# Earlier weight blocks, one-pass slot words, regrouped layer products and a separate last pair of slots in a graph and mixture-of-experts kernel

**Profiler page.** The page is one execution under the profiler, slowest core; times in us unless marked ns, Lnnn a source line. Parts: engine busy times, 40 slices in busy tenths (PEclk is TensorE's granted clock), DMA queues, the critical chain, the costliest instruction groups (busy, mean ns, idle before and its releaser), DMA issues.

```text
span 561.6 us, 10545 instructions
## 1 busy us (share of the span) xinstructions
PE 499.5 (89%) x2384; PEld 405.3 (72%) x2385; DVE 352.4 (63%) x703; ACT 290.8 (52%) x488; POOL 234.3 (42%) x303
## 2 busy tenths in 40 slices
PE   1789999999999984788999999997997999999991
PEld 1568887788777763766887788886876888778881
DVE  5797855646667584477566667666766856666440
ACT  2664644434243413326567666765866766664440
POOL 5584502321625352244344444443434454444441
PEclk9999999999999995579999999997998999999996
DMA  8522215555444528138657776778498676534442
GB/s 303 198 76 75 84 50 193 198 168 188 130 174 152 187 77 312 41 125 286 164 126 194 187 203 154 180 195 216 123 299 213 158 218 152 146 60 78 77 81 46
DMA packets 33192, 88.29 MB, mean 157 GB/s; under 512 B 6064, under 2 KB 6208, under 8 KB 33040
## 3 DMA queue, kind: packets, MB, share of 16 engines
q1 hardware_dynamic: 18912, 56.53, 30.7%
q0 software_dynamic: 9648, 23.09, 20.9%
q10 hardware_dynamic: 4608, 8.39, 3.9%
HBM read 68.60 MB, written 19.40 MB: 157 GB/s over the span
## 4 chain that ended last, share of the span: by engine, by line
PE 51%; DVE 18%; ACT 8%; issue 7%; POOL 6%; DMA 4%; DVEq 2%; ACTq 1%; SPq 1%; POOLq 0%
PE ps L1407 10%; PE ps L1406 10%; PE ps L1408 10%; PE ps L1253 5%; PE ps L1240 4%; DVE w_lo L1172 3%; PE ps L1403 3%; PE ps L1426 3%; ACT w_hi L803 2%; POOL rstd L555 2%; DMA w_raw<-in_w 2%; DVE adj_lo L922 2%; ACT adj_hi L671 2%; PE ps L1398 2%; ACT xn L700 2%
## 5 line engine op out<-in xcount | busy, mean ns | idle before, releaser
L830 ACT ACTIVATE g_sb<-ps,be_sb,g_sb 128x128 f32<-128x128 f32 x160 | 60.1, 458 | 78.9 <-PE ps L1426 78.9
L598 POOL DMA_INDIRECT xg<-xn_rows,tok_i x45 | 49.9, 1110 | 105.2 <-ACT gate L809 66.3
L1172 DVE TENSOR_TENSOR w_lo<-w_raw,w_hi x58 | 68.5, 1222 | 28.1 <-ACT w_hi L803 19.5
L1270 PE MATMUL ps<-sup,adj_hi 128*128 128x512 f32 x192 | 78.3, 408 | 2.3 <-DVE adj_lo L922 2.3
L1270 PE MATMUL ps<-sup,adj_lo 128*128 128x512 f32 x192 | 75.3, 392 | 0.0
L631 POOL DMA_INDIRECT out<-y_sb,scat_i x39 | 64.3, 1649 | 16.3 <-issue 11.7
L1408 PE MATMUL ps<-w_lo,xt_hi 128*128 (+1 forms) x168 | 68.7, 409 | 0.0
L1407 PE MATMUL ps<-w_hi,xt_lo 128*128 (+1 forms) x168 | 68.6, 408 | 0.0
L1406 PE MATMUL ps<-w_hi,xt_hi 128*128 (+1 forms) x168 | 68.6, 408 | 0.0
L922 DVE SCALAR_TENSOR_TENSOR adj_lo<-adj_raw,small,adj_hi 128x1024 fp32r<-128x1024 f32 x32 | 40.7, 1273 | 39.6 <-ACT adj_hi L671 39.5
L1407 PE MATMUL ps<-w_hi,gt_lo 128*128 (+1 forms) x160 | 63.9, 399 | 0.0
(11 more groups left out here) (172 smaller groups left out, 1001.7 us busy)
## 6 DMA issues: line engine op xcount, KB each, us to landing
w_raw<-in_w SPq DMA_DIRECT2D x64, 512.0 KB
adj_raw<-in_adj_steps SPq DMA_DIRECT2D x32, 512.0 KB, 3.5
out<-x_sb ACTq DMA_DIRECT2D x16, 256.0 KB, 3.0
xn_rows<-xn ACTq DMA_DIRECT2D x16, 256.0 KB, 2.9
x_sb<-in_x SPq DMA_DIRECT2D x3, 1024.0 KB, 12.6
gw_raw<-in_gnn_w SPq DMA_DIRECT2D x1, 1024.0 KB, 5.1
x_sb<-in_x SPq DMA_DIRECT2D x2, 512.0 KB, 7.1
xg<-xn_rows,tok_i POOLq DMA_INDIRECT x45
```

The costliest lines, as they stand in the source:

```text
L598: return pool.indirect_dma_start(xg[:, s % 2, :], None, xn_rows, bass.IndirectOffsetOnAxis(ap=tok_i[:, s:s + 1], axis=0)).then_inc(gathere ...
L830: ins = act.activation(g_sb[:, par, c * P:(c + 1) * P], ht_ps(par)[:, c * P:(c + 1) * P], ACT.Gelu, scale=g1_sb[:, bass.ds(e_s * C + c, 1) ...
L1172: ins = dve.tensor_tensor(w_lo[:, n, at], w_raw[:, n, :, :].rearrange("p a n -> p (a n)")[:, at], w_hi[:, n, at].bitcast(F32), ALU.subtract)
L1270: ins = pe.matmul(acc_bank(t), part[:, n % 2, k * P:(k + 1) * P], sup[:, first_k + k, :], start=first_k + k == 0 and part is adj_hi, stop= ...
```

**Starting point.**

| What | Value |
|---|---|
| Time, median of three runs | 562.18 us (562.1 to 565.27) |
| Profiled execution's own time | 563.38 us |
| Span of the profile | 561.6 us |
| TensorE busy | 499.5 us (89%) |
| VectorE busy | 352.4 us (63%) |
| ScalarE busy | 290.8 us (52%) |
| GpSimd busy | 234.3 us (42%) |
| Mean granted TensorE clock | 0.949 |
| An adjacency block, issue to landing, median | 3.5 us |

**Reference program.**

```python
def reference(x, adj, ...):                     # x 2048x512, adj 2048x2048
    x = x + gnn(layernorm(x), adj, ...)         # 4-bit rounding, two products, relu
    x = x + ffn(layernorm(x), ...)
...
logits = x_flat @ Wr + br                       # 16 experts
topk_w, topk_idx = top_k(softmax(logits), 2)
topk_w = topk_w / sum(topk_w)
h = einsum('nc,ech->neh', x_flat, W1) + b1      # 512 to 512, per expert
h = gelu(layernorm(h) * g1 + be1)               # exact gelu
expert_out = einsum('neh,eho->neo', h, W2) + b2
y = sum over the two chosen experts of topk_w * expert_out
```

**Modification.** The weight blocks of the first two experts, both layers, are issued in halves behind eight of the adjacency blocks, and the biases four windows ahead of them. The words come from six products with the rounded type, and VectorE puts them together from five-bit fields. The first four gathers are issued together into four buffers. A layer's products are grouped by kind, each group with the wait that it needs. The last pair of slots stands outside the loop, and nothing is gathered, split or computed for slots beyond it.

```diff
-NO_WORD = sum((E - 1) * E ** i for i in range(5))
+FIELD = 5
+NO_WORD = sum((E - 1) << FIELD * i for i in range(5))
+BIAS_OUT_IN, WEIGHTS_IN = 6, 10
...
-           ("page", 1), ("page_1", 1), ("word_of", 2 * 5), ("begin_of", 2), ("first_rank", E),
+           ("page", 1), ("page_1", 1), ("word_of", 2 * 3), ("first_rank", E),
...
+            def load_half(n, h, at, par):
+                sp.dma_start(w_raw[:, n, par, h * HALF:(h + 1) * HALF],
+                             w_dram[n][at, h * HALF:(h + 1) * HALF]).then_inc(raw_in[n], 16)
+
+            def load_bias(n, e, ring):
+                sp.dma_start(bias_row[n][0:2, ring].bitcast(F32), bias_dram[n, e]).then_inc(raw_in[n], 16)
+
+            def load_layer(n, e, at, par, ring):
+                load_bias(n, e, ring)
+                for h in range(2):
+                    load_half(n, h, at, par)
+
+            def load_static(n, e):
+                sp.wait_ge(raw_in[n], e * 48)
+                sp.wait_ge(split_lo[n], e - 1)
+                load_layer(n, e, slice(e * P, (e + 1) * P), e % 2, slice(e % 4 * D, (e % 4 + 1) * D))
+
+            def store_biases():
+
+                sp.wait_ge(bias_ok, 1)
+                for n in range(2):
+                    for h, half in enumerate((bias_hi, bias_lo)):
+                        sp.dma_start(bias_dram[n, :, h, :], half[32 * n:32 * n + E, :].bitcast(F32)).then_inc(bias_out, 16)
+
+            def first_weights(i):
+
+                n, e, h = i // 2 % 2, i // 4, i % 2
+                if not h:
+                    if e:
+                        sp.wait_ge(raw_in[n], e * 48)
+                    load_bias(n, e, slice(e * D, (e + 1) * D))
+                load_half(n, h, slice(e * P, (e + 1) * P), e)
+
...
                 sp.wait_ge(adj_lo_ok, n - 1)
                 load_adj(n)
...
+                w = n - STEPS
+                if w == BIAS_OUT_IN:
+                    store_biases()
+                if w == WEIGHTS_IN:
+                    sp.wait_ge(bias_out, 64)
+                    sp.wait_ge(bias_zero, 2)
+                if WEIGHTS_IN <= w < WEIGHTS_IN + 8:
+                    first_weights(w - WEIGHTS_IN)
+                if w == 14:
                     give_gates(0)
-                if n == STEPS + 20:
+                if w == 20:
...
-                for h, half in enumerate((bias_hi, bias_lo)):
-                    sp.dma_start(bias_dram[n, :, h, :], half[32 * n:32 * n + E, :].bitcast(F32)).then_inc(bias_out, 16)
-            sp.wait_ge(bias_out, 64)
-            sp.wait_ge(bias_zero, 2)
-            for n, e in ((0, 0), (1, 0), (0, 1), (1, 1)):
-                load_static(n, e)
-            give_gates(3)
-            give_gates(4)
+            for b in range(2, 5):
+                give_gates(b)
...
             def gather(s):
+                to, landed = (xg_first, first_in) if s < 2 else (xg, gathered)
                 return pool.indirect_dma_start(
-                    xg[:, s % 2, :], None, xn_rows,
-                    bass.IndirectOffsetOnAxis(ap=tok_i[:, s:s + 1], axis=0)).then_inc(gathered[s % 2], 16)
+                    to[:, s % 2, :], None, xn_rows,
+                    bass.IndirectOffsetOnAxis(ap=tok_i[:, s:s + 1], axis=0)).then_inc(landed[s % 2], 16)
...
-            gather(0)
-            gather(1)
+            for s in range(4):
+                gather(s)
             pool.wait_ge(table_ok, 1)
-            for s in range(2, 4):
-                pool.wait_ge(gate_ok, s - 1)
-                gather(s)
-            live = pool.value_load(pairs[0:1, 0:1], min_val=1, max_val=SLOTS // 2)
...
-            for j in range(1, SLOTS // 2):
-                with pool.If(live > j):
+            for j in range(1, SLOTS // 2 - 1):
+                with pool.If(rest > j - 1):
...
-                        slot_rstd(s + 1)
-            pool.tensor_copy(idx_s[:, :], scat_i[:, bass.ds(live * 2 - 1, 1)]).then_inc(idx_ok, 1)
+
+            def give_last(back, done, starts):
+
+                par = (3 - back) % 2
+                pool.wait_ge(y_ok, rest * 2 + (4 + back))
+                pool.wait_ge(scattered[par], done)
+                pool.wait_ge(scattered[1 - par], starts)
+                add_rows(idx_s[:, back:back + 1], par)
+
+            pool.tensor_copy(idx_s[:, :], scat_i[:, bass.ds(rest * 2 + 1, 3)]).then_inc(idx_ok, 1)
+            earlier, word = load_begins(pool, rest), load_begins(pool, rest + 1)
+            slot_rstd(rest * 2 + 3, 1)
             pool.wait_ge(idx_ok, 1)
-            pool.wait_ge(y_ok, live * 2 + 2)
+            give_last(0, rest * 16 + 16, (earlier >> 1) * 16 + rest * 16 + 16)
+            give_last(1, rest * 16 + 32, (word & 1) * 16 + rest * 16 + 16)
+            give_last(2, rest * 16 + 32, (word >> 1) * 16 + rest * 16 + 32)
             for i in range(2):
-                pool.wait_ge(scattered[i], live * 16 + 16 * (1 - i))
...
-            def slot(s, par, word, landed):
+            def slot(s, par, word, landed, last=False):
...
-                slot_x_hi(s + 3, 1 - par)
-                slot_gate(s + 3, 1 - par, expert_in(word, par + 3))
+                if not last:
+                    slot_x_hi(s + 3, 1 - par)
+                    slot_gate(s + 3, 1 - par, expert_in(word, par + 3))
                 split_next(1, e_s, starts_in(word, par))
-                split_next(0, e_a, starts_in(word, par + 2))
+                if not last:
+                    split_next(0, e_a, starts_in(word, par + 2))
...
-            with act.Fori(1, SLOTS // 2) as j:
-                with act.If(j < live):
+            with act.Fori(1, SLOTS // 2 - 1) as j:
+                with act.If(j < rest + 1):
...
-            gated(live * 2 - 1, 1, live * 16)
+            word = load_plan(act, rest + 1)
+            for par in range(2):
+                slot(rest * 2 + (2 + par), par, word, rest * 16 + (16 + 16 * par), last=True)
+            gated(rest * 2 + 3, 1, rest * 16 + 32)
...
-            split_piece(0, 0, 0, 1)
             find(4)
...
             ins.then_inc(sel_ok, 1)
+            for piece in range(C):
+                split_piece(0, 0, piece, 1)
 
             dve.wait_ge(compact_mm, 1)
...
             dve.wait_ge(words_mm, 1)
-            dve.tensor_scalar(begins[:, :], words_ps[:, SLOTS // 2:SLOTS], 0.0, None, ALU.add)
-            dve.tensor_scalar(plan[:, :], words_ps[:, 0:SLOTS // 2], float(NO_WORD), None, ALU.add).then_inc(table_ok, 1)
-            for piece in range(1, C):
-                split_piece(0, 0, piece, 1)
-
+
+
+            link(dve.tensor_scalar(fields[:, :], words_ps, 0.0, None, ALU.add))
+
+            def field(kind, i):
+
+                at = kind * TAB + i
+                return fields[:, at:at + SLOTS].rearrange("p (n two) -> p n two", two=2)[:, :, 0]
+
+            dve.scalar_tensor_tensor(begins[:, :], field(2, 1), 2.0, field(2, 0), ALU.mult, ALU.add)
+            link(dve.scalar_tensor_tensor(words_f[:, :], field(1, 4), 2.0 ** FIELD, field(0, 3), ALU.mult, ALU.add))
+            for i in (2, 1, 0):
+                link(dve.scalar_tensor_tensor(words_f[:, :], words_f[:, :], 2.0 ** FIELD, field(0, i), ALU.mult, ALU.add))
+            dve.tensor_scalar(plan[:, :], words_f[:, :], float(NO_WORD), None, ALU.add).then_inc(table_ok, 1)
+            split(0, 1, 2)
...
-            split(0, 1, 2)
...
                     own.leave(0)
+            word = load_plan(dve, rest + 1)
+            slot_g_lo(rest * 2 + 2, 0)
+            slot_h_hat(rest * 2 + 3, 1)
+            split_next(1, expert_in(word, 0), starts_in(word, 0))
+            slot_g_lo(rest * 2 + 3, 1)
+            split_next(1, expert_in(word, 1), starts_in(word, 1))
...
-            PAIRS = SLOTS // 2
-            for at, name, count in ((0, "word_of", 5), (PAIRS, "begin_of", 2)):
-                for i in range(count):
-                    for h in range(2):
-                        col = 2 * i + h if name == "word_of" else i
-                        ins = pe.matmul(words_ps[:, at:at + PAIRS], const(name)[:, col:col + 1].to_broadcast([P, P]),
-                                        sel[:, h, i:i + 2 * PAIRS].rearrange("p (n two) -> p n two", two=2)[:, :, 0],
-                                        start=i == 0 and h == 0, stop=i == count - 1 and h == 1)
+            for kind in range(3):
+                for h in range(2):
+                    col = 2 * kind + h
+                    ins = pe.matmul(words_ps[:, kind * TAB:(kind + 1) * TAB], word_r[:, col:col + 1].to_broadcast([P, P]),
+                                    sel[:, h, :], start=h == 0, stop=h == 1)
             ins.then_inc(words_mm, 1)
...
             def rows_t(s, par, landed):
-                pe.wait_ge(gathered[par], landed)
+                rows, rows_in = (xg_first, first_in) if isinstance(s, int) and s < 2 else (xg, gathered)
+                pe.wait_ge(rows_in[par], landed)
                 for c in range(C):
-                    ins = pe.transpose(xt_ps(par)[:, c * P:(c + 1) * P], xg[:, par, c * P:(c + 1) * P], ident)
```

(165 more changed lines are left out.)

1 line of the change is left out of this document (removed).

**Outcome.** New time over old: 0.9665, so faster.

| | Before | After |
|---|---|---|
| Time, median of four runs | 562.99 us (562.1 to 565.27) | 544.63 us (542.91 to 545.69) |
| Span of the profile | 561.6 us | 542.2 us |
| TensorE busy | 499.5 us | 484.6 us |
| Mean granted TensorE clock | 0.949 | 0.965 |

The ratio is 0.9665 with a 95% interval of 0.9623 to 0.9707, 18.4 us less by the medians. The spans of the two profiled executions are 19.4 us apart. 43 gathers still run for 40 slots (45 before), so three of them still fetch rows that nothing uses.

A forecast was written before the change was run, and what follows sets the result against it. It took a dependent chain ahead of the slots, a nearly always busy TensorE in them, and unused layers and a write's landing at the end as limits: 562.2 - 11.5 - 3 - 7, about 541 us, range 531 to 549.

The forecast's parts named there:

- The weights ahead of the slots: Between adjacency product and first slots: early loading removes ScalarE's two weight waits, about 8 of 14 us; 9.5 with words.
- The words: Ahead of the first layer: word products of 6.13 us become six one-pass products and seven small VectorE operations, about 3.
- Early gathers of the third and fourth slot: At the first slots: gathers two and three no longer wait for a buffer, 2 us.
- The order of products: In the slots: TensorE begins on coarse weights instead of waiting 5.9 us for VectorE's remainders; 3 us counted.
- The end: After the last used slots: two unused layers go (6.94 us) and the last write follows its layer; 7 us.
- The way to a slower time: In the adjacency stage: weight halves delay eight blocks by 3.5 us each, 28 us lost, near 569 us; slower 0.02.

**Why the prediction was right.**

541 us were predicted, 531 to 549 as the range; 544.63 us were measured. The main cause of the gain is the early loading of the first weight blocks: with that alone undone the kernel took 552.2 us, 7.6 of the 18.4 us. The order of products follows (549.72 us without it, 5.1) and the separate end (548.63 us without it, 4.0). The three make 16.7 us; the rest was not isolated. By the spread of four runs each, these three are uncertain by 3.0, 1.6 and 2.4 us (95%, estimated), so their order rests on the traces too: there the normalised rows of slot 38, the second last, came 6.6 us later with the loads late and 5.3 with the old order of products, each less what the execution was late by the end of the adjacency stage.

- **The weights ahead of the slots, 9.5 us with the words: right.** The prediction took the two weight waits, 7.75 and 6.29 us, as what held up the ranking, and expected 8 of the 14 us to show, with the first layer at 230 to 231 us. The position list came 7.4 us earlier and the first layer at 231.40, 9.1 us earlier; with the loads late again both waits were back (7.81 and 5.80 us) and the list 6.3 us later.
- **The words: costed rightly, and worth nothing alone once the weights are early.** Products and VectorE's work were put at about 3 us and took 3.0 (224.15 to 227.18). But the first layer waits for gathered rows, which arrive at 229.26. With the old words put back the first layer came 0.6 us later, and the kernel took 543.98 us, no more than with the new ones.
- **Early gathers of the third and fourth slot, 2 us: this step failed.** The prediction gave no row for it. In the kernel before, TensorE waited 0.2 us for the third slot's rows, so there was nothing to gain there; the third slot gained only 0.4 us more than the first. In the faster kernel the late issue makes a wait of 2.06 us and delays the next rows by 2.6 us, of which 1.0 was left at the end of that profiled execution; its time was 543.8 us, not more than with the early issue within the spread.
- **The order of products, 3 us: the mechanism was right, the term too small.** The prediction counted the wait for the weights' remainders, 5.9 us in two stalls, and not the clock behind it. At the first stall, a wait of 2.96 us was followed by a layer of 5.70 us at a granted clock of 0.50; after, TensorE used the wait for eight products, and the clock stayed at 1.00. At the second, the wait of 2.98 us shrank too, but another idle time of 1.45 us took its place, and the clock fell all the same (0.61 before, 0.63 after). The slots gained 5.5 us, 2.0 in idle time of TensorE and 3.5 in its busy time for as many products, with a mean granted clock of 0.97 before and 0.99 after; 4.4 came at the first stall and 0.6 at the second. With the order alone undone the 4.4 came back there, and the kernel took 549.72 us.
- **The end, 7 us: the mechanism was right, the term too large; 3.6 in the trace, 4.0 by the run with the old end.** The prediction counted the two layers for unused slots in full (6.94 us), let the last write follow its rows, and kept 9.3 us from that write to the end. From the normalised rows of slot 38, the second last, to the finished rows of the last slot the change gave 3.4 us (21.18 before, 17.79 after). Two things were left out there. Each engine's loop still steps over four unused pairs before the last one: with loops of exactly the needed length this stretch took 15.66 us, and the kernel 542.54 us, 2.1 less. And with the unused layers gone, TensorE waits for the normalised rows of the last slot, 1.66 us, and still 1.16 with exact loops. The last write came 1.62 us behind its rows before and comes 0.96 behind them now, since the second last write waits for the landing of the one before it and GpSimd issues them in turn; and its 9.7 us to the end are 0.4 longer than before (532.50 to 542.2, 552.31 to 561.6). 3.4 and 0.7 less 0.4 make the 3.6 within rounding.
- **The way to a slower time, adjacency blocks held up by the weight halves: did not happen.** The stage ends at 205.24 us against 205.34, and a block lands in 3.4 us against 3.5 (median of all 32), though the DMA share between 110 and 160 us rose from 0.51 to 0.71.

The total came out close in part by luck: in the traces, 10.3 us came ahead of the third slot for the 11.5 predicted, 5.5 in the slots for 3, and 3.6 at the end for 7. The shortfalls of 1.2 and 3.4 us were partly made up by the 2.5 us that the slots gave beyond the forecast.

**What to carry to other kernels.**

Find which wait ends last on the chain between two stages and look for spare transfer time ahead of it: four blocks of 1 MB moved into a stage in which TensorE was busy 49.15 of 50 us cost nothing that shows and gave 7.6 us. When products need operands that arrive one after another, put those whose operands come first at the front of the group; what that saves is the wait, and where no other idle time takes its place, also the layer at half clock behind it. When work is peeled off a loop of variable length, count what the engines spend on skipped passes before the peeled part, and which landing each write waits for.

**What was not expected of the hardware.**

Waits of 2.96 and 3.18 us on TensorE were followed by a full layer at a granted clock of 0.50, but one of 2.98 us by 0.96 at first (426 to 430 us) and 0.61 then. Waits of 1.9 us were followed by 0.53 in one execution and by 1.00 in another, at the same layer, and an idle time of 1.45 us by 0.63; what decides this stays open. Four skipped loop passes cost about 2 us ahead of the work behind them: TensorE stood idle 1.07 us as "issue", and VectorE's "issue" time of 4.04 us ended 1.17 us behind the arrival of its input (521.18 to 522.35).
